# Sixteen columns in each tile's last group, short-term sums on ScalarE and TensorE, and a reordered start and end

## The chip, the cores and the metric

The kernel runs on one core of one Trainium2 chip. The metric is the device time of an execution in microseconds (us). Five engines share the work: TensorE (PE; its weight loads are listed as PEld), VectorE (DVE), ScalarE (ACT), GpSimd (POOL) and SyncE (SP), which here only issues transfers.

## The reference

For 2048 users with 200 history items of 128 numbers each, an attention over the items, a sum over the last few items and a gate between the two give one vector for each user, which is normalised:

```python
mean_hist = (hist_items * maskf[..., None]).sum(1) / (maskf.sum(1, keepdims=True) + 1e-06)
q = mean_hist @ Wq.T
scores = einsum('bd,btd->bt', q, hist_items @ Wk.T) * scale + log(decay + 1e-12)   # masked: -inf
long_term = einsum('bt,btd->bd', softmax(scores), hist_items @ Wv.T)
short_term = (hist_items * lk[..., None]).sum(1) / denom      # lk: the last 5 of the first cnt items
user = g * short_term + (1.0 - g) * long_term                 # g: a sigmoid of popularity and age
return (user - mu) / sqrt(var + 1e-05) * ln_gamma + ln_beta
```

All numbers are float32. `hist_items` has 210 MB and is read once.

## The kernel before, in words

**Tiling.** 32 users make a group (two chunks of 16, index `c`), four groups make a tile of 128 users; there are 64 groups and 16 tiles. A group's items lie in one of six slots of `x`, as 128 partitions (16 users by 8 blocks of time) by 2 chunks by `J` = 25 columns by 128. SyncE loads a group in two pieces as soon as its slot is free.

**The order.** Each engine has its program written out by hand, a loop `step(i)` over the groups; semaphores tie the engines together. The place of a step is `i % 4`: 0 is a tile's first group, 3 its last. In step `i`

- TensorE sums group `i+1` under its mask (`masked_sums`, into `sums_ps`), turns these sums (`turn_sums`, into `turn_ps`), makes the queries of group `i+1` (`queries`), and between them does the attention sums of group `i-2` (`attention_sums`, into `attn_ps`) in three parts. In even steps it turns attended sums (L721), in place 3 it projects a tile (`project_values`, L731).
- ScalarE copies what TensorE has left (`copy_sums` L521, `copy_mean` L528, `copy_query` L536), and between these copies it sums products (`sum_products`, L487): chunk 1 of group `i-1`, then chunk 0 of group `i`, one instruction for a column, each followed by a read of the accumulator.
- GpSimd makes those products (`multiply`, L376: the columns from 14 to 24 of a chunk times the query, 11 columns), the mask weights of group `i+2` (L387; VectorE makes them for each tile's first group), and three indirect transfers a tile (`fetch_gate_values` in place 2, `fetch_windows` in place 3). It has two buffers of products, one for each chunk, so a product waits until ScalarE has summed the same chunk of the group before.
- VectorE scores the first 14 columns of each chunk by itself (`score`, L836; `SV = [14, 14]`), and between scores does the softmax of group `i-1` (`add_logs` L861 waits for ScalarE's sums), the attention weights (L892), the closing of a tile (`close`, in place 0 of two tiles later) and in place 1 the five steps of `short_term` (L1060, L1065): window item times its gate, added up, into `short_sb`.

`upto(n)` in VectorE's step emits scores up to the n-th column. Four times in the program, at steps 3 and 4, 19 and 20, 35 and 36, 51 and 52, VectorE also makes a batch of gates.

**The start** counts the masks (L924), makes scales (L930, L933), takes the logarithm of the decay (ScalarE), marks the masked entries (`mark_logs`, L976) and turns all logarithms by TensorE (`turn_logs`, seven parts; `copy_turned_logs` copies the odd ones by ScalarE, the even ones by VectorE).

## Time and profile before

| | |
|---|---|
| median of 3 runs | 611.55 us (609.97 to 611.83) |
| the profiled execution's own time | 612.65 us |
| its span in the profile | 610.7 us, mean granted TensorE clock 0.973 |
| busy, of the span | DVE 569.2, POOL 535.8, PE 530.6, ACT 528.6, PEld 344.0 us |
| moved by the transfers | 220.07 MB, mean 360 GB/s |

Busy time of an engine is the time in which at least one of its instructions runs. An instruction's length in the timeline can overlap the next one of the same engine, so what one more costs is the distance from its start to the next start. TensorE's matmuls on float32 leave two records each. The granted clock is given as a share of 2.4 GHz: 0.50 in a stretch means 1.2 GHz all through it.

### The profile page before, as it was taken

Reading aid. Unit: us, or ns where it says so; the run is one execution under the profiler, and the core shown is the slowest. Engines: PE = TensorE matmul, PEld = TensorE weight load, DVE = VectorE, ACT = ScalarE, POOL = GpSimd, SP = SyncE. Lnnn points to the kernel's source line nnn. Section 1 sums busy time; section 2 is a strip of 40 time slices with the busy share of each in tenths; the row PEclk is TensorE's granted clock in tenths of the full one; section 3 lists DMA queues with packets and bytes.
Section 4 is the critical chain, followed back from the end, with each engine's and each line's share of the span. In section 5 each row is a group of like instructions: output and inputs, shape, how many; then the busy total and the mean of one; then the engine's idle time right before and its main releaser. Section 6 shows DMA issues by size and latency. Waiting matters only on the chain.

```text
span 610.7 us, 24785 instructions
## 1 busy us (share of the span) xinstructions
PE 530.6 (87%) x7744; PEld 344.0 (56%) x7744; DVE 569.2 (93%) x4547; ACT 528.6 (87%) x3164; POOL 535.8 (88%) x247
## 2 busy tenths in 40 slices
PE   0678898998989889898989998898998988999956
PEld 0445565665656555565656565565666555566634
DVE  6688899998999999899998999999999999999994
ACT  3388889988999998899989899889989988999993
POOL 5689899998899989899997999899999997989970
PEclk9988899998999999899999999899999998999998
DMA  8999999999999999899998999899999998999300
GB/s 285 405 413 409 401 408 407 381 399 351 398 372 395 414 376 390 335 400 374 400 408 337 404 379 374 333 412 404 371 403 378 398 385 339 405 384 405 148 25 9
DMA packets 42034, 220.07 MB, mean 360 GB/s; under 512 B 5168, under 2 KB 7856, under 8 KB 41776
## 3 DMA queue, kind: packets, MB, share of 16 engines
q1 hardware_dynamic: 36144, 211.80, 87.7%
q0 software_dynamic: 2304, 5.33, 2.3%
q10 hardware_dynamic: 3456, 1.38, 0.9%
q8 instruction: 61, 1.00, 0.6%
q14 instruction: 69, 0.57, 0.2%
HBM read 217.44 MB, written 1.05 MB: 358 GB/s over the span
## 4 chain that ended last, share of the span: by engine, by line
POOL 44%; PE 17%; ACT 17%; issue 11%; DVE 9%; DMA 1%; POOLq 0%; ACTq 0%; DVEq 0%
POOL products L376 31%; ACT products L487 12%; PE attn_ps L625 7%; POOL mask_w L387 6%; DVE unused_v L836 4%; PE query_ps L666 3%; PE sums_ps L625 3%; POOL age_win L402 3%; POOL window L414 2%; PE turn_ps L655 2%; POOL pop_win L402 2%; ACT attended L506 2%; PE turn_ps L721 1%; ACT sums_sb L521 1%; DMA alpha<-n_L_rec_decay_alpha_dram 1%
## 5 line engine op out<-in xcount | busy, mean ns | idle before, releaser
L376 POOL TENSOR_TENSOR products<-x,query_sb 128x1408 f32<-128x1408 f32 x128 | 409.1, 3207 | 38.6 <-ACT products L487 35.2
L487 ACT ACTIVATE products<-products 128x128 f32<-128x128 f32 x1408 | 413.9, 298 | 29.0 <-POOL products L376 28.8
L836 DVE CUSTOM_DVE_ANT_0 unused_v<-x,query_ps 128x128 bf16<-128x128 f32 x1792 | 416.8, 283 | 3.8 <-ACT query_sb L536 3.8
L487 ACT ACTIVATION_READ_ACCUMULATOR products<-products 128x1 f32 x1408 | 268.2, 190 | 0.0
L625 PE MATMUL attn_ps<-x,attn_w 128*32 128x256 f32 (+1 forms) x3328 | 231.0, 386 | 14.1 <-DVE attn_w L892 13.0
L625 PE MATMUL sums_ps<-x,mask_w 128*32 128x256 f32 (+1 forms) x3328 | 198.5, 378 | 1.9 <-issue 1.1
L625 PEld LDWEIGHTS sums_ps<-x,mask_w 128*32 128x32 f32 (+1 forms) x3328 | 124.3, 110 | 61.9 <-issue 5.5
L836 DVE DVE_READ_ACCUMULATOR2_ANT raw<- 128x1 f32 x1792 | 153.4, 86 | 0.0
L625 PEld LDWEIGHTS attn_ps<-x,attn_w 128*32 128x32 f32 (+1 forms) x3328 | 103.2, 110 | 80.9 <-DVE attn_w L892 22.0
L387 POOL TENSOR_TENSOR mask_w<-marks,own 128x800 f32<-128x800 f32 x49 | 76.2, 1555 | 5.2 <-DVE marks L812 4.9
L655 PE MATMUL turn_ps<-pick,sums_sb 128*128 128x32 f32 x256 | 40.4, 281 | 40.4 <-ACT sums_sb L521 39.9
L655 PEld LDWEIGHTS turn_ps<-pick,sums_sb 128*128 128x128 f32 x256 | 33.4, 190 | 68.9 <-ACT sums_sb L521 67.3
L892 DVE TENSOR_TENSOR attn_w<-exps,vector_ps 128x800 f32<-128x800 f32 x64 | 63.1, 986 | 0.9 <-ACT exps L498 0.8
L666 PEld LDWEIGHTS query_ps<-qk,mean_t 128*128 128x128 f32 x256 | 35.9, 203 | 27.9 <-ACT mean_t L528 16.4
L666 PE MATMUL query_ps<-qk,mean_t 128*128 128x128 f32 x256 | 48.8, 317 | 1.0 <-ACT mean_t L528 1.0
L521 ACT ACTIVATE sums_sb<-sums_ps,scales 128x256 f32<-128x256 f32 x64 | 29.5, 461 | 10.1 <-PE sums_ps L625 10.1
L536 ACT ACTIVATE query_sb<-query_ps 128x256 f32<-128x256 f32 x64 | 24.6, 384 | 15.1 <-PE query_ps L666 11.5
L861 DVE CUSTOM_DVE_ANT_0 raw<-raw,vector_ps 128x25 f32<-128x25 f32 x128 | 18.0, 180 | 18.6 <-ACT products L487 18.5
L721 PE MATMUL turn_ps<-pick,attended 128*128 128x32 f32 x256 | 34.5, 279 | 0.7 <-ACT attended L506 0.7
L721 PEld LDWEIGHTS turn_ps<-pick,attended 128*128 128x128 f32 x256 | 31.0, 191 | 2.0 <-ACT attended L506 0.9
L528 ACT ACTIVATE mean_t<-turn_ps 128x256 f32<-128x256 f32 x64 | 24.0, 375 | 5.3 <-PE turn_ps L655 4.3
L402 POOL DMA_INDIRECT pop_win<-n_r_hist_popularity_dram,row_idx x16 | 15.8, 990 | 6.7 <-DVE row_idx L967 4.3
(118 smaller groups left out, 344.9 us busy)
## 6 DMA issues: line engine op xcount, KB each, us to landing
x<-in_r_hist_items_dram SPq DMA_DIRECT2D x64, 1664.0 KB, 8.0
x<-in_r_hist_items_dram SPq DMA_DIRECT2D x64, 1536.0 KB, 11.8
x<-in_r_hist_age_hours_dram SPq DMA_DIRECT2D x1, 1600.0 KB, 9.8
out_dram<-result ACTq DMA_DIRECT2D x16, 64.0 KB, 4.4
attn_w<-in_r_hist_mask_dram SPq DMA_DIRECT2D x1, 400.0 KB, 5.3
pop_win<-n_r_hist_popularity_dram,row_idx POOLq DMA_INDIRECT x16, 5.7
age_win<-in_r_hist_age_hours_dram,row_idx POOLq DMA_INDIRECT x16, 5.7
window<-in_r_hist_items_dram,row_idx POOLq DMA_INDIRECT x16, 7.4
```

The costliest lines, as they stand in the source:

```text
L376: nc.gpsimd.tensor_tensor(products[c][:, :, :], x[g.const % X_SLOTS][:, c, SV[c]:J, :], query_sb[g.const % 2][:, c:c + 1, :].to_broadcast( ...
L387: nc.gpsimd.tensor_tensor(mask_w[g.const % 2][:, :, :, :].rearrange("p c j b -> p (c j) b"), marks[:, first:first + CHUNKS, :].rearrange(" ...
L402: nc.gpsimd.indirect_dma_start(out=values[:, k.const, :], out_offset=None, in_=source[:, :], in_offset=bass.IndirectOffsetOnAxis(ap=row_id ...
L487: ins = nc.scalar.activation(products[c][:, j, :], products[c][:, j, :], ACT.Copy, accum_out=raw[g.const % 2][:, c, SV[c] + j:SV[c] + j + 1])
L521: nc.scalar.activation(sums_sb[:, :, :].rearrange("p s d -> p (s d)"), sums_ps[:, 0:2 * D], ACT.Copy, scale=scales[:, g.const:g.const + 1] ...
L536: nc.scalar.activation(query_sb[g.const % 2][:, :, :].rearrange("p c d -> p (c d)"), query_ps[g.const % 2][:, 0:CHUNKS * D], ACT.Copy).the ...
L625: ins = nc.tensor.matmul(out[at:at + USERS_PER_CHUNK * size, 0:D * size], weights[:, c, j:j + size, :].rearrange("p j b -> p (j b)"), x[g. ...
L655: mm = pe.matmul(mean_t_ps, sums_sb[:, s, :], pick[:, s, :, :].rearrange("p c b -> p (c b)"), start=(s == 0), stop=(s == 1))
L666: mm = pe.matmul(query_ps[g.const % 2][:, D * c:D * (c + 1)], users.rearrange("p b t -> p (b t)"), qk[:, :], start=True, stop=True)
L721: mm = pe.matmul(attended_t_ps[:, at:at + GROUP], attended[:, g.const % 2, s, :], pick[:, s, :, :].rearrange("p c b -> p (c b)"), start=(s ...
L836: ins = nc.vector.tensor_tensor_reduce(unused_v[:, UNUSED_BLOCK * (block % UNUSED_BLOCKS) + at, :], x[g.const % X_SLOTS][:, c, j, :], quer ...
L892: nc.vector.tensor_tensor(attn_w[:, g.const % 2, :].rearrange("p (j b) -> p j b", b=USERS_PER_CHUNK), exps[g.const % 2][:, :, :].rearrange ...
```

## The change

Three things change.

1. In the last group of each tile (place 3) VectorE scores 16 columns of each chunk and not 14 (`SV_LAST`). GpSimd multiplies, and ScalarE sums, 9 columns of a chunk there and not 11. The four added scores stand at the end of VectorE's step, behind the attention weights.
2. The short-term sums leave VectorE. ScalarE weighs the five window items in place (`weigh_window`, place 1), TensorE adds them with the identity as weights into `turn_ps` (`sum_window`, place 2), and ScalarE's copy of the turned attended sums in place 3 takes both halves, 256 columns and not 128, into `tile_sb`.
3. The ends. The first mask load is split; the counts `cnt`, `cnt_eps` and `inv_eps` lie in PSUM and not in SBUF; `mark_logs` is in two parts; TensorE turns parts 0 and 1 of the logarithms between the halves of the first masked sums; the copies of the turned logarithms move. At the end, tile 14 is closed behind the last attention weights.

```diff
 SV = [14, 14]
+SV_LAST = [16, 16]
...
+    def vector_columns(g):
+        return SV_LAST if g.const % GROUPS_PER_TILE == GROUPS_PER_TILE - 1 else SV
...
-        cnt_q = sb("cnt_q", [P, 3, USERS_PER_CHUNK])
-        cnt, cnt_eps, inv_eps = [cnt_q[:, n, :] for n in range(3)]
...
+        cnt, cnt_eps, inv_eps = [vector_ps[:, 448 + USERS_PER_CHUNK * n:448 + USERS_PER_CHUNK * (n + 1)] for n in range(3)]
...
-                nc.gpsimd.tensor_tensor(products[c][:, :, :], x[g.const % X_SLOTS][:, c, SV[c]:J, :],
-                                        query_sb[g.const % 2][:, c:c + 1, :].to_broadcast([P, SP_[c], D]), ALU.mult)\
+                first = vector_columns(g)[c]
+                nc.gpsimd.tensor_tensor(products[c][:, 0:J - first, :], x[g.const % X_SLOTS][:, c, first:J, :],
+                                        query_sb[g.const % 2][:, c:c + 1, :].to_broadcast([P, J - first, D]), ALU.mult)\
                     .then_inc(products_ready, 1)
...
             def copy_attended_t(k):
                 act.wait_ge(attended_turned, k.times(GROUPS_PER_TILE, GROUPS_PER_TILE))
+                act.wait_ge(window_summed, k.times(1, 1))
                 if k.due(1):
                     act.wait_ge(long_ready, k.times(1))
-                nc.scalar.activation(attended_t[:, :], attended_t_ps, ACT.Copy).then_inc(attended_copied, 1)
+                    act.wait_ge(user_ready, k.times(1))
+                nc.scalar.activation(tile_sb[:, :, :].rearrange("p n u -> p (n u)"), tile_ps, ACT.Copy).then_inc(attended_copied, 1)
...
+            def weigh_window(k, first, end):
+                if first == 0:
+                    act.wait_ge(window_loaded, k.times(16, 16))
+                    act.wait_ge(gates_ready, 2 * batch_of(k.const) + 2)
+                for w in range(first, end):
+                    ins = nc.scalar.activation(window[:, w, :], window[:, w, :], ACT.Copy,
+                                               scale=gate_win[:, k.const, w:w + 1])
+                if end == WINDOW:
+                    ins.then_inc(window_weighted, 1)
...
                 if behind:
                     exponentials(i - 1)
+                if place == 1 and (i - 5).inside(0, GROUPS):
+                    weigh_window((i - 5).per(GROUPS_PER_TILE), 0, WINDOW)
...
+            def sum_window(k):
+                pe.wait_ge(window_weighted, k.times(1, 1))
+                if k.due(1):
+                    pe.wait_ge(attended_copied, k.times(1))
+                for w in range(WINDOW):
+                    mm = pe.matmul(short_ps, ident[:, :], window[:, w, :], start=(w == 0), stop=(w == WINDOW - 1))
+                mm.then_inc(window_summed, 1)
...
                 if ahead:
                     masked_sums(i + 1, 0)
                     masked_sums(i + 1, 1)
+                if i.const % GROUPS_PER_TILE == 2 and (i - 6).inside(0, GROUPS):
+                    sum_window((i - 6).per(GROUPS_PER_TILE))
...
             masked_sums(Step(0), 0)
+            turn_logs(0)
+            turn_logs(1)
             masked_sums(Step(0), 1)
             turn_sums(Step(0))
             queries(Step(0))
-            for n in range(4):
-                turn_logs(n)
+            turn_logs(2)
+            turn_logs(3)
...
-                for w in range(WINDOW):
-                    if short:
-                        short_term(ks, w)
-                    upto(19 + w)
...
                 if behind:
                     build_attention_weights(d)
+                upto(sum(vector_columns(i)))
+
+                for part in range(5) if finish and not load else ():
+                    close(kf, part)
...
-            mark_logs()
+
+            mark_logs(0, TURNS[1][1])
+            mark_logs(TURNS[1][1], J)
+            copy_turned_logs(0)
             run_steps(step, 0, GROUPS + 5)
```

Three places show how the instructions stand. The first is TensorE's program in a step of place 2; `sums_ps<-x,mask_w` are the masked sums of the next group, `attn_ps<-x,attn_w` is the first part of the attention sums, `turn_ps<-pick,sums_sb` is `turn_sums`. Before:

```order
L625 MATMUL sums_ps<-x,mask_w 32x256 x24
L625 MATMUL sums_ps<-x,mask_w 16x128 x2
L625 MATMUL attn_ps<-x,attn_w 32x256 x8
L655 MATMUL turn_ps<-pick,sums_sb 128x32 x2
L625 MATMUL attn_ps<-x,attn_w 32x256 x8
```

And with the change:

```order
L657 MATMUL sums_ps<-x,mask_w 32x256 x24
L657 MATMUL sums_ps<-x,mask_w 16x128 x2
L764 MATMUL turn_ps<-window,ident 128x128 x5
L657 MATMUL attn_ps<-x,attn_w 32x256 x8
L687 MATMUL turn_ps<-pick,sums_sb 128x32 x2
```

Five matmuls of 128x128 stand between the masked sums and the attention sums, ahead of `turn_sums`.

The second is ScalarE's program across places 1 and 2, from the copy of the queries on; `products,raw<-products` are the column sums, and the transfer stores a finished tile. Before:

```order
L536 ACTIVATE query_sb<-query_ps 128x256
L487 ACTIVATE products,raw<-products 128x128 x3
L498 ACTIVATE exps<-raw 128x50
L548 DMA out_dram<-result 128x128
L487 ACTIVATE products,raw<-products 128x128 x5
```

And with the change:

```order
L554 ACTIVATE query_sb<-query_ps 128x256
L503 ACTIVATE products,raw<-products 128x128 x3
L514 ACTIVATE exps<-raw 128x50
L562 ACTIVATE window<-window,gate_win 128x128 x5
L576 DMA out_dram<-result 128x128
L503 ACTIVATE products,raw<-products 128x128 x5
```

The weighing of the window stands behind the exponentials and ahead of the last column sums of place 1.

The third is GpSimd's program from the end of place 2 to the end of place 3; `products<-x,query_sb` is `multiply`, 1408 being 11 columns and 1152 being 9. Before:

```order
L376 TENSOR_TENSOR products<-x,query_sb 128x1408 x2
L414 DMA window<-in_r_hist_items_dram,row_idx 128x640
L387 TENSOR_TENSOR mask_w<-marks,own 128x800
L376 TENSOR_TENSOR products<-x,query_sb 128x1408 x2
```

And with the change:

```order
L391 TENSOR_TENSOR products<-x,query_sb 128x1408
L391 TENSOR_TENSOR products<-x,query_sb 128x1152
L429 DMA window<-in_r_hist_items_dram,row_idx 128x640
L402 TENSOR_TENSOR mask_w<-marks,own 128x800
L391 TENSOR_TENSOR products<-x,query_sb 128x1152
L391 TENSOR_TENSOR products<-x,query_sb 128x1408
```

Only the two products of the tile's last group are shorter; nothing changes its place.

## Rows read from the trace of the kernel before

**Rows 1.** Busy time by engine in stretches between window fetches, a tile each (tile 0 on).
```profile
core 0: us, PE busy (x) PEld busy (x) DVE busy (x) ACT busy (x) POOL busy (x), PEclk, DMA share, GB/s
59.77:94.99 35.22, 32.17 (x476) 21.16 (x468) 32.63 (x268) 30.93 (x191) 31.89 (x13) 0.95 1.01 403
94.99:129.63 34.64, 31.71 (x486) 20.95 (x482) 34.50 (x287) 32.23 (x198) 32.92 (x14) 1.00 1.00 394
129.63:165.86 36.23, 33.57 (x487) 21.63 (x482) 33.80 (x280) 32.25 (x198) 32.91 (x15) 0.95 0.96 379
...
200.48:236.27 35.79, 32.39 (x488) 20.52 (x482) 35.18 (x291) 32.79 (x200) 32.94 (x14) 1.00 0.99 387
```

**Rows 2.** Waits of the whole span: who waited, on whom, sum, times, longest.
```profile
PE turn_ps L655 <- ACT sums_sb L521: 39.9, 36, 1.8
POOL products L376 <- ACT products L487: 35.2, 31, 3.1
```

**Rows 3.** Timeline of TensorE, 104 to 144 us: start, length, instruction, count, idle before.
```profile
104.69 0.63 PE L655 MATMUL turn_ps<-pick,sums_sb 128*128 128x32 f32 x4 [1.69 <-ACT sums_sb L521]
...
106.25 0.71 PE L666 MATMUL query_ps<-qk,mean_t 128*128 128x128 f32 x4
106.89 1.27 PE L625 MATMUL attn_ps<-x,attn_w 128*32 128x256 f32 x20
...
121.45 0.63 PE L655 MATMUL turn_ps<-pick,sums_sb 128*128 128x32 f32 x4 [0.99 <-ACT sums_sb L521]
...
139.33 0.63 PE L655 MATMUL turn_ps<-pick,sums_sb 128*128 128x32 f32 x4 [1.69 <-ACT sums_sb L521]
...
141.94 2.35 PE L625 MATMUL attn_ps<-x,attn_w 128*32 128x256 f32 x20
```

**Rows 4.** Busy time by engine in one stretch at the lower clock; columns as in group 1.
```profile
141.00:144.40 3.40, 3.40 (x28) 2.08 (x28) 3.40 (x28) 2.85 (x19) 2.16 (x1) 0.50 0.76 309
```

**Rows 5.** Timeline of GpSimd in the tile from 94.99 us.
```profile
109.59 3.23 POOL L376 TENSOR_TENSOR products<-x,query_sb 128x1408 f32<-128x1408 f32 x1 [1.05 <-ACT products L487]
...
120.86 0.98 POOL L402 DMA_INDIRECT pop_win<-n_r_hist_popularity_dram,row_idx  x1 [0.16 <-issue]
...
123.11 6.36 POOL L376 TENSOR_TENSOR products<-x,query_sb 128x1408 f32<-128x1408 f32 x2
129.63 0.98 POOL L414 DMA_INDIRECT window<-in_r_hist_items_dram,row_idx  x1 [0.16 <-issue]
...
132.15 6.37 POOL L376 TENSOR_TENSOR products<-x,query_sb 128x1408 f32<-128x1408 f32 x2
```

**Rows 6.** Timeline of ScalarE in the same tile.
```profile
128.99 0.29 ACT L487 ACTIVATE products<-products 128x128 f32<-128x128 f32 x1
...
129.28 0.25 ACT L513 ACTIVATE attended_t<-turn_ps 128x128 f32<-128x128 f32 x1
129.44 0.46 ACT L521 ACTIVATE sums_sb<-sums_ps,scales 128x256 f32<-128x256 f32 x1
```

**Rows 7.** Timeline of VectorE in a short-term step.
```profile
114.98 0.35 DVE L1060 TENSOR_SCALAR vector_ps<-window,gate_win 128x128 f32<-128x128 f32 x1
115.24 0.28 DVE L836 CUSTOM_DVE_ANT_0 unused_v<-x,query_ps 128x128 bf16<-128x128 f32 x1
...
115.44 0.35 DVE L1065 SCALAR_TENSOR_TENSOR vector_ps<-window,gate_win,vector_ps 128x128 f32<-128x128 f32 x1
```

**Rows 8.** Timeline of all engines at the start.
```profile
9.88 2.86 POOL L396 TENSOR_SCALAR attn_w<-attn_w 128x3200 uint8<-128x3200 uint8 x1
11.64 1.12 DVE L930 TENSOR_SCALAR cnt_q<-cnt_q 128x16 f32<-128x16 f32 x1
...
12.67 2.57 DVE L933 TENSOR_SCALAR attended<-cnt_q,result 128x16 f32<-128x16 f32 x8
...
17.18 0.16 DVE L954 TENSOR_SCALAR user_sb<-max_ps 128x16 f32<-128x16 f32 x1
```

**Rows 9.** Timeline of TensorE at the end.
```profile
604.83 1.08 PE L721 MATMUL turn_ps<-pick,attended 128*128 128x32 f32 x8 [0.70 <-ACT attended L506]
```

More of the change, by code:

```diff
@@ L485, in sum_products @@
                     act.wait_ge(products_ready, g.times(CHUNKS, c + 1))
-                for j in range(first, end):
+                start = vector_columns(g)[c]
+                for j in range(first, min(end, J - start)):
                     ins = nc.scalar.activation(products[c][:, j, :], products[c][:, j, :], ACT.Copy,
-                                               accum_out=raw[g.const % 2][:, c, SV[c] + j:SV[c] + j + 1])
-                if end == SP_[c]:
+                                               accum_out=raw[g.const % 2][:, c, start + j:start + j + 1])
+                if first < J - start <= end:
                     ins.then_inc(scored_a, 1)
@@ L585, in step @@
                 if load:
-                    sum_products(i, 0, 9, SP_[0])
+                    sum_products(i, 0, rest, SP_[0])
             log_decay()
+            copy_turned_logs(1)
             copy_sums(Step(0))
@@ L591, in _ @@
             copy_query(Step(0))
-            copy_turned_logs(1)
             sum_products(Step(0), 0, 0, 4)
@@ L662, in queries @@
                 if g.due(1, -1):
-                    pe.wait_ge(scored_v, g.times(SCORED, -SCORED))
+                    pe.wait_ge(scored_v, scored_before(g - 1))
                 for c in range(CHUNKS):
@@ L729, in project_values @@
                 if k.due(1):
-                    pe.wait_ge(short_sums, k.times(WINDOW + 1))
-                pe.matmul(long_ps, attended_t[:, :], wv_t[:, :], start=True, stop=True).then_inc(long_ready, 1)
+                    pe.wait_ge(user_ready, k.times(1))
+                pe.matmul(long_ps, attended_t, wv_t[:, :], start=True, stop=True).then_inc(long_ready, 1)
             def step(i):
@@ L832, in score @@
                     dve.wait_ge(query_copied, g.times(1, 1))
-                block, at = divmod(g.times(sum(SV), sum(SV[:c]) + j), UNUSED_BLOCK)
+                block, at = divmod(UNUSED_BLOCK * scored_before(g) + sum(vector_columns(g)[:c]) + j, UNUSED_BLOCK)
                 if at == 0 and block >= UNUSED_BLOCKS:
@@ L1115, in step @@
                 place = i.const % GROUPS_PER_TILE
-                short, ks = place == 1 and (i - 5).inside(0, GROUPS), (i - 5).per(GROUPS_PER_TILE)
                 finish, kf = place == 0 and (i - 8).inside(0, GROUPS), (i - 8).per(GROUPS_PER_TILE)
@@ L1123, in upto @@
                     nonlocal at
-                    for column in range(at, min(n, sum(SV))) if load else ():
-                        score(i, int(column >= SV[0]), column - SV[0] * (column >= SV[0]))
-                    at = n
+                    columns = vector_columns(i)
+                    for column in range(at, min(n, sum(columns))) if load else ():
+                        score(i, int(column >= columns[0]), column - columns[0] * (column >= columns[0]))
+                    at = max(at, n)
                 if place == 2 and (i - 6).inside(0, GROUPS):
@@ L1148, in step @@
                 if i.const == 0:
-                    upto(11)
-                    copy_turned_logs(2)
-                for part in range(5):
+                    upto(18)
+                    copy_turned_logs(4)
+                for part in range(5) if load else ():
                     if finish:
```

100 lines of the change are left out of this document (50 added, 50 removed).

## The prediction

> **What bounds the kernel now.** I first cut the span at the window fetches, one a tile, and read the busy time of each engine between them [rows 1]. The reader is to see two kinds of tile. A plain one takes 34.64 us at full clock; six of the fifteen stretches from 59.77 to 590.43 us (together 530.66, so 35.38 on average) have a clock of 0.95 and take up to 36.2; three are longer since VectorE makes gates there (35.79 at full clock, with 35.18 of it busy). And in a plain tile no engine stands out: POOL 32.92, ACT 32.23, PE 31.71, DVE 33.80 (in the tile from 129.63 us), with the DMA share at 1.00. A tile lasts only 0.84 us longer than its busiest engine works. So the question is which chain sets the 34.64, and what the low clock costs.
>
> The waits say that the engines wait for one another in a ring: TensorE for ScalarE's sums, GpSimd for ScalarE's column sums [rows 2]. No wait for a load of x stands there. The ring closes as follows in the timelines. GpSimd waits once in the tile, 1.05 us, at the first product of place 1 [rows 5], then works on to 135.3, the end of the first product of the pair at 132.15, chunk 1 of place 3: 25.8 us. ScalarE starts its place 0 only then, works through 22 column sums and its copies, and so lets GpSimd begin place 1: the 34.64 leave 8.8 for that. A product can run ahead of its sum by one group only, so each step costs the larger of what GpSimd and ScalarE need for it. Place 0 is set by ScalarE, the others by GpSimd.
>
> TensorE idles where ScalarE's copy of the sums is late: 1.69 us at 104.69 in place 0, 0.99 at 121.45 in place 2, 1.69 again at 139.33 in the next place 0 [rows 3]. Behind this last one the clock falls: the twenty records at 141.94 take 2.35 us where the twenty at 106.89 take 1.27 [rows 3], and 141.0 to 144.4 us lie at 0.50, the 1.2 GHz level [rows 4]. In that stretch the share of the transfers drops to 0.76, so a fall is felt everywhere. A tile with a fall is 36.23 - 34.64 = 1.6 us longer. I looked at all six: each fall stands a little behind an idle time of 1.7 to 1.8 us of TensorE in or just ahead of place 0; others, as that at 104.69, pass without a fall.
>
> **The change part by part, for each tile.**
>
> GpSimd: a product takes 3.19 us for 11 columns (two in 6.37) [rows 5], so 0.29 a column; two products of 9 columns save 4 x 0.29 = 1.16. POOL goes to 31.8.
>
> ScalarE: a column sum costs 0.29 from its start to the next [rows 6]; four fewer save 1.2. Weighing the window is five copies of 128 columns. The trace has no such copy with a scale from SBUF to SBUF; the nearest below is the copy of the turned sums, 0.16 likewise, the nearest above a column sum with its accumulator read, 0.29 [rows 6]. I take 0.16, since there is no accumulator to read: 0.8 (up to 1.5). The wider copy costs some 0.2 (0.46 against 0.25 for the two forms [rows 6]). Net -0.2, but moved: place 3's and place 0's sums get shorter by 0.6 each, place 1 longer by 0.8.
>
> VectorE: a short-term step costs 0.26 between two scores, the next score 0.20 [rows 7]. Five steps leave, -1.3, four scores come, +0.8: DVE goes from 33.80 to 33.3. Gate tiles go from 35.18 to 34.7.
>
> TensorE: five matmuls of 128 columns on 128x128 weights. The queries are two such and cost 106.89 - 106.25 = 0.64 [rows 3], so five cost 1.6. PE goes from 31.71 to 33.3. They stand ahead of `turn_sums` in place 2, just where 0.99 us is idle; the other 0.6 delays `turn_sums`, behind which ScalarE's `copy_mean` and then the queries wait. ScalarE has that in place 2, where GpSimd needs 8.8 us (two products, and 2.4 with the two indirect transfers up to 123.11 [rows 5]) and ScalarE about 8.1. The new wait of `sum_window` for the weighing has some 2 us in hand: the weighing would end near 117.5, the masked sums of place 2 near 119.3.
>
> The ring, step by step, the larger of GpSimd and ScalarE: place 0 8.2 (ScalarE's 8.8, less 0.6), place 1 8.4 (ScalarE lacks the deviation and the copy of attended sums there, an estimated 1.1 to 1.2 of the 8.8, and gets 0.8; GpSimd has two products and a mask, 7.9), place 2 8.8, place 3 7.9 (GpSimd: two products and the 2.5 from 129.63 to 132.15, 9.0 with its issue, less 1.16). That is 33.3 where it was 34.6. So the ring is no longer above the rest; it lies level with three others at 33.3: DVE, PE, and the transfers, which moved 403 GB/s in the first tile, at a share of 1.01 [rows 1]; a tile's 34.64 x 394 = 13.6 MB would take 33.9 at that rate. With four bounds level I allow 0.65 for their waits on each other, less than the 0.84 of today: 33.95. Bounds: 33.4 (no waits) and 34.6 (nothing gained).
>
> The clock: with the ring shorter, ScalarE reaches the sums of place 0 some 1.7 us earlier, and the 0.99 in place 2 is filled. TensorE would be idle 0.6 us in a tile and not 2.9, so I expect no falls. The Trainium skill (TensorE: Matmul & The Clock Gate, "HAM oscillation") says that waits between bursts of matmuls throttle the clock; the falls behind the idle times agree. It also says ("A second HAM failure mode") that frequent short idles between groups of matmuls do it too. By this rule the falls would stay though the long gap goes; that is rival 1.
>
> Twelve plain tiles at 33.95 and three with gates at 34.7 + 0.4 = 35.1 make 512.7, which is 18.0 less than 530.7.
>
> The start: the scales chain, L930 and L933, takes 1.12 and 2.57 us, where a like one that reads PSUM takes 0.16 [rows 8]. L930 ends as GpSimd's L396 does, at 12.74. In PSUM the nine would take 9 x 0.1 to 0.16, so TensorE may begin 0 to 2.6 earlier. Against this the first masked sums now have the turns of eight columns (about 1.07) between their halves, and their second half needs the load of x. On the other side a copy of logarithms leaves step 0. I take 1.0 for the first products, and place 3's first product in tile 0 gives 0.6: -1.6 ahead of 59.77. The Trainium skill (SBUF — State Buffer, on the shared port pair) says that a VectorE copy or tensor_scalar in a two-port mode and a GpSimd operation lock each other out for a whole instruction; the end of L930 agrees. By the rule the full 2.6 would come at that point.
>
> The end: behind the last fetch, product and sums of 9 columns save 0.58 + 0.58. But the last `sum_window` stands behind the last attention sums, ahead of the turn that waits 0.70 us for ScalarE's copy [rows 9], so 1.6 adds 0.9 at full clock. Net -0.2. Closing tile 14 later is free: VectorE waited there for ScalarE anyway, and if that cover were gone it would cost its 1.2.
>
> Sum: 18.0 + 1.6 + 0.2 = 19.8, from the execution's own 612.65: 592.9. That execution lies 1.1 above the median. I say 593.
>
> **The rivals.** (1) The falls stay. TensorE has then no slack to take them, each costs 1.6; six give 9.6: 602.5. For it: other idle times than the long one exist; against: all six falls had the long one ahead. (2) The transfers are the bound. The share is at 0.99 to 1.00 in the 34.64 tiles; if it means that they can't go faster, plain tiles stay at 34.6 and those with gates at 35.8, while the falls go: 522.6, so -8.1 - 1.8: 602.7. For it: the share; against: 403 GB/s in the first tile, and no wait for x in the list of waits. (3) Other side: TensorE at 33.3 is the bound and the clock falls not six times but twice a tile, since `sum_window` moves the idle time rather than fills it. Two falls add 3.2: 36.5 a tile, 15 x (36.5 - 35.38) = +16.8, less 1.8: 627. It decides from 1.5 falls a tile on (33.3 + 1.5 x 1.6 = 35.7, +0.3% with the ends' gain). Against: PE idle falls, not rises. (4) The change moves work between level engines and nothing comes of it, ring and falls as they are but for the ends: 611.
>
> **How the numbers follow.** Forecast 0.60 (its own range 587 to 599, by 33.5 to 34.35 a plain tile), rival 1 0.15, rival 2 0.13, rival 3 0.04, rival 4 0.08. The range takes the forecast's and the two at 602 to 603: 587 to 604. A measurement here tells 0.3% (1.8 us) from no change. Faster: the first three, 0.88, and a bit of rival 4: 0.90; same 0.05; slower 0.05.
>
> **What would show it.** Right: tiles of 33.7 to 34.3 us between window fetches; PE and DVE both near 33.3 busy; the clock at 1.00 in nearly all; the wait of `turn_sums` for `sums_sb` well below 39.9 us; GpSimd's wait for ScalarE moved to place 1 and 2. The five matmuls 1.6 us, the five copies 0.8. First product at 25, not 26.11. Wrong: stretches at 0.50 that remain (rival 1); waits of TensorE for loads of x (rival 2); copies at 0.3 each, which put ScalarE's place 1 at 9.1 and the ring at 34.0; a start no earlier, as the half of the masked sums waits for x.

## The result, and the profile after

The changed kernel takes 604.68 us (median of 4 runs, 604.0 to 604.94), beside 611.37 (609.97 to 611.83) for the kernel before in the same measurement: ratio 0.9882, 95% interval 0.9856 to 0.9908. Run again beside its variants it gave 604.06 (0.9876, 0.9839 to 0.9914). So it is faster by 1.2%, and not by the 3% of the forecast; 604.68 lies just outside the range of 587 to 604. The profiled execution took 604.0, its span 602.2 against 610.7.

The stretches between window fetches, after. They answer to [rows 1]; the first column is the stretch and its length, then the busy time of each engine, the granted clock, the share and the rate of the transfers.
```profile
core 0: us, PE busy (x) PEld busy (x) DVE busy (x) ACT busy (x) POOL busy (x), PEclk, DMA share, GB/s
57.65:92.63 34.98, 32.98 (x504) 22.68 (x496) 33.47 (x292) 32.19 (x193) 31.78 (x15) 1.00 1.01 412
92.63:127.29 34.66, 33.03 (x500) 22.07 (x494) 33.49 (x283) 32.62 (x195) 31.81 (x14) 1.00 1.01 405
127.29:161.96 34.67, 33.02 (x500) 22.06 (x494) 33.43 (x283) 32.62 (x195) 31.82 (x15) 1.00 1.00 393
...
196.64:232.49 35.85, 33.23 (x500) 21.94 (x492) 34.44 (x297) 32.80 (x196) 31.82 (x14) 1.00 0.98 380
...
511.69:545.75 34.06, 32.95 (x502) 22.05 (x494) 33.64 (x285) 32.73 (x195) 29.92 (x12) 1.00 0.99 398
```
Two things are to be seen. The clock stands at 1.00 in all fifteen stretches, where six had 0.95 before. And a plain tile takes 34.67 (the last two, in which GpSimd has fewer fetches to make, 34.06), where one at full clock took 34.64 [rows 1]: the 2 + 2 columns and five VectorE steps that were taken off bought nothing there. The busy times came out nearly as forecast (PE 33.0 for 33.3, DVE 33.4 for 33.3, POOL 31.8 for 31.8, ACT 32.6 for 32.0), so no engine's own work explains the 34.67. The transfers don't either: the first tile has 412 GB/s, and TensorE waits for x in two places only.

The account over the span: fetch to fetch, fifteen tiles take 522.2 where they took 531.6 (-9.5, nearly all of it the six clock falls at 1.6 each); the first fetch starts at 57.65 and not at 58.78 (-1.1); from the last fetch to the end 22.4 us and not 20.3 (+2.1). The sum is -8.5. (The 59.77 at which the prediction let its first tile begin is the end of that fetch; its 530.7 leaves that 1.0 us out.) The two ends are those of one execution: the same kernel profiled again (after_again) had its first fetch at 56.54 and 21.4 us behind its last.

The waits of the whole span, after; the first two rows answer to [rows 2].
```profile
PE turn_ps L687 <- ACT sums_sb L539: 30.2, 44, 2.8
POOL products L391 <- ACT products L503: 42.3, 36, 2.1
ACT products L503 <- POOL products L391: 22.8, 31, 3.3
```
TensorE's wait for the sums is shorter, but GpSimd's for ScalarE grew from 35.2 to 42.3. GpSimd's timeline in the second tile says where, beside [rows 5].
```profile
106.35 3.22 POOL L391 TENSOR_TENSOR products<-x,query_sb 128x1408 f32<-128x1408 f32 x1 [0.73 <-ACT products L503]
109.53 1.55 POOL L402 TENSOR_TENSOR mask_w<-marks,own 128x800 f32<-128x800 f32 x1
111.04 3.21 POOL L391 TENSOR_TENSOR products<-x,query_sb 128x1408 f32<-128x1408 f32 x1
115.72 3.19 POOL L391 TENSOR_TENSOR products<-x,query_sb 128x1408 f32<-128x1408 f32 x1 [1.48 <-ACT products L503]
```
The second wait, 1.48 us ahead of place 2's first product, was not there in the tile of [rows 5]. What stood in ScalarE's way is in its timeline (answering to [rows 6]).
```profile
97.81 0.31 ACT L503 ACTIVATE products<-products 128x128 f32<-128x128 f32 x1 [0.45 <-POOL products L391]
...
113.30 0.23 ACT L514 ACTIVATE exps<-raw 128x50 f32<-128x50 f32 x1
113.44 1.55 ACT L562 ACTIVATE window<-window,gate_win 128x128 f32<-128x128 f32 x5
...
124.54 0.31 ACT L503 ACTIVATE products<-products 128x128 f32<-128x128 f32 x1 [0.81 <-POOL products L391]
```
The next instruction starts at 114.90, so the five weighing copies hold ScalarE for 1.46 us, 0.29 each and not 0.16. And behind them, at 124.54, ScalarE in turn waits 0.81 for GpSimd. The copies make GpSimd late, and GpSimd's lateness is then ScalarE's idle time. The ring by its own rows: place 0 8.5 us (97.81 to 106.3), place 1 9.4 (to 115.7), place 2 8.8 and place 3 7.9 as forecast; sum 34.6.

TensorE's timeline in the same tile, beside [rows 3].
```profile
101.44 0.63 PE L687 MATMUL turn_ps<-pick,sums_sb 128*128 128x32 f32 x4 [0.15 <-ACT sums_sb L539]
...
111.34 0.71 PE L698 MATMUL query_ps<-qk,mean_t 128*128 128x128 f32 x4
...
116.00 1.38 PE L764 MATMUL turn_ps<-window,ident 128*128 128x128 f32 x10
117.31 1.07 PE L657 MATMUL attn_ps<-x,attn_w 128*32 128x256 f32 x16
119.39 0.63 PE L687 MATMUL turn_ps<-pick,sums_sb 128*128 128x32 f32 x4 [1.01 <-ACT sums_sb L539]
```
The five matmuls hold TensorE for 1.31 us (forecast 1.6). They did not fill place 2's gap: it is 1.01 where it was 0.99, for ScalarE, held up by the copies, is late with the sums there (with the copies taken out, in no_weigh below, the tile from 91.96 has no gap in place 2). The gap that did shrink is place 0's, the first line, from 1.69 to 0.15; a gap of 0.46 stands in place 3, where it was 0.16. No fall of the clock follows any of them.

### The profile page after: what moved, and what is told of

It is laid out like the page before. It is cut to its first block and busy times, and to the rows that moved or that the text cites. A ratio compares the mean times of both kernels' runs of the same rounds, so it can differ in the third digit from the quotient of the medians.

```text
span 602.2 us, 25156 instructions
## 1 busy us (share of the span) xinstructions
PE 542.4 (90%) x7904; PEld 360.2 (60%) x7904; DVE 556.7 (92%) x4597; ACT 534.4 (89%) x3116; POOL 518.1 (86%) x247
## 3 DMA queue, kind: packets, MB, share of 16 engines
q10 hardware_dynamic: 3456, 1.38, 0.8%
## 5 line engine op out<-in xcount | busy, mean ns | idle before, releaser
L391 POOL TENSOR_TENSOR products<-x,query_sb 128x1408 f32<-128x1408 f32 (+1 forms) x128 | 391.4, 3068 | 47.9 <-ACT products L503 42.3
L882 DVE CUSTOM_DVE_ANT_0 unused_v<-x,query_ps 128x128 bf16<-128x128 f32 x1856 | 426.2, 282 | 3.9 <-ACT query_sb L554 3.7
L503 ACT ACTIVATE products<-products 128x128 f32<-128x128 f32 x1344 | 394.9, 298 | 22.8 <-POOL products L391 22.8
L503 ACT ACTIVATION_READ_ACCUMULATOR products<-products 128x1 f32 x1344 | 255.9, 190 | 0.0
L657 PE MATMUL attn_ps<-x,attn_w 128*32 128x256 f32 (+1 forms) x3328 | 228.0, 381 | 7.9 <-DVE attn_w L938 7.8
L882 DVE DVE_READ_ACCUMULATOR2_ANT raw<- 128x1 f32 x1856 | 155.5, 84 | 0.0
L687 PEld LDWEIGHTS turn_ps<-pick,sums_sb 128*128 128x128 f32 x256 | 33.4, 190 | 59.2 <-ACT sums_sb L539 57.6
L698 PEld LDWEIGHTS query_ps<-qk,mean_t 128*128 128x128 f32 x256 | 33.7, 192 | 26.5 <-issue 13.6
L698 PE MATMUL query_ps<-qk,mean_t 128*128 128x128 f32 x256 | 46.1, 303 | 1.0 <-ACT mean_t L546 1.0
L562 ACT ACTIVATE window<-window,gate_win 128x128 f32<-128x128 f32 x80 | 24.9, 388 | 0.0
```

What stands on the lines that cost most here:

```text
L391: nc.gpsimd.tensor_tensor(products[c][:, 0:J - first, :], x[g.const % X_SLOTS][:, c, first:J, :], query_sb[g.const % 2][:, c:c + 1, :].to_ ...
L503: ins = nc.scalar.activation(products[c][:, j, :], products[c][:, j, :], ACT.Copy, accum_out=raw[g.const % 2][:, c, start + j:start + j + 1])
L562: ins = nc.scalar.activation(window[:, w, :], window[:, w, :], ACT.Copy, scale=gate_win[:, k.const, w:w + 1])
L657: ins = nc.tensor.matmul(out[at:at + USERS_PER_CHUNK * size, 0:D * size], weights[:, c, j:j + size, :].rearrange("p j b -> p (j b)"), x[g. ...
L687: mm = pe.matmul(mean_t_ps, sums_sb[:, s, :], pick[:, s, :, :].rearrange("p c b -> p (c b)"), start=(s == 0), stop=(s == 1))
L698: mm = pe.matmul(query_ps[g.const % 2][:, D * c:D * (c + 1)], users.rearrange("p b t -> p (b t)"), qk[:, :], start=True, stop=True)
```

## The experiments

Each was compared with the kernel before on its own chip, where that had medians of 614.33 us (no_weigh, weigh_place2, cols14, short_on_vector), 611.83 (columns_alone, copy_prices and the two with one row) and 611.27 (the rest). So times from different chips are compared by their ratios and not by the us; where one run only was made, its profile is what counts. "Plain" tiles are those without gates.

**1. no_weigh: the weighing copies taken out.**
```
-                for w in range(first, end):
-                    ins = nc.scalar.activation(window[:, w, :], window[:, w, :], ACT.Copy,
+                for w in range(first, 1):
+                    ins = nc.scalar.activation(window[:, w, 0:1], window[:, w, 0:1], ACT.Copy,
```


> ScalarE weighs one number of the window instead of five items, so the short-term part of the output is not weighed; all waits stay. Theory R (the ring of GpSimd and ScalarE sets the tile: ScalarE's places 0 and 1, GpSimd's places 2 and 3): place 1 goes from 9.4 to about 8.0 us, the ring to 33.3, a plain tile to 33.4 to 33.8 (PE 33.0, DVE 33.3 busy), the time to 588 to 593 us. Rival D (the transfers of x, at a share of 1.00, set 34.67): a plain tile stays at 34.6, the time at 603 to 605.

Measured: 597.77 us, span 596.0. Two tiles between fetches, the same columns as above:
```profile
91.96:125.36 33.40, 32.94 (x500) 22.06 (x493) 33.40 (x284) 31.48 (x191) 31.81 (x14) 1.00 1.02 412
...
158.82:193.98 35.16, 33.22 (x502) 21.36 (x494) 34.43 (x291) 31.89 (x193) 31.89 (x15) 1.00 1.00 399
```
The second and third tile take 33.40 and 33.46. The one narrow copy that is left costs 0.19 from its start to the next, so 1.27 went from place 1 and 1.25 from the tile. The figure is that of theory R, but R's 33.3 was a ring without the copies; the prediction's 33.3 had 0.8 for them in it. VectorE has no more room either: it is busy all 33.40. From the fourth tile on it does not last, and the 588 to 593 us of theory R did not come; plain tiles take 34.0 to 35.2 (12 plain ones: mean 34.33). The list of waits says why:
```profile
PEld sums_ps L657 <- DMA x<-in_r_hist_items_dram: 26.4, 26, 2.0
```
26 waits for x, where the changed kernel has 2 (1.9 us). So 33.4 is too fast for the loads.

**2. weigh_place2: the same copies, at the start of place 2.**
```
+                if place == 2 and (i - 6).inside(0, GROUPS):
+                    weigh_window((i - 6).per(GROUPS_PER_TILE), 0, WINDOW)
                 if behind:
                     sum_products(i - 1, 1, 0, 3)
...
-                if place == 1 and (i - 5).inside(0, GROUPS):
-                    weigh_window((i - 5).per(GROUPS_PER_TILE), 0, WINDOW)
```


> The five weighing copies stand at the start of ScalarE's place 2 instead of near the end of place 1. R: place 1 falls to 8.0, place 2 rises from GpSimd's 8.8 to ScalarE's 8.1 + 1.5 = 9.6, so a tile gets 0.7 shorter: 33.9, and the time 593 to 596. D: no change, 603 to 605. A third, that only ScalarE's total load counts: no change either.

Measured: 597.78 us (596.77 to 598.05, 4 runs), ratio 0.9752 (0.97 to 0.9805), span 596.3.
```profile
126.51:160.59 34.08, 32.95 (x502) 22.07 (x494) 33.44 (x281) 32.74 (x195) 31.85 (x15) 1.00 1.01 400
```
ScalarE does the same work (32.74 busy), but plain tiles take 34.08 to 34.11 for most of the run (34.75 at most; mean of the twelve 34.20). That is 0.2 more than theory R had. Its timeline starts the copies at almost the same moment as in the changed kernel, yet behind place 1's last two sums of chunk 0 instead of ahead of them, so GpSimd is let go before them, not after:
```profile
113.83 1.56 ACT L562 ACTIVATE window<-window,gate_win 128x128 f32<-128x128 f32 x5
...
131.70 0.31 ACT L503 ACTIVATE products<-products 128x128 f32<-128x128 f32 x1 [0.41 <-POOL products L391]
```
The 0.81 of waiting for GpSimd in place 2 is gone, used by the copies. Of the kernels that do all of the work this one has the lowest ratio, clear of the changed kernel's 0.9876 (0.9839 to 0.9914).

**3. copy_prices: what a copy costs.** Four series of five behind the last store.
```
+            for w in range(5):
+                nc.scalar.activation(products[0][:, w, :], window[:, 0, :], ACT.Copy, scale=gate_win[:, 0, 0:1])
...
+                nc.scalar.activation(products[0][:, 5 + w, :], window[:, 0, :], ACT.Copy)
...
+                nc.scalar.activation(products[1][:, w, :], query_ps[0][:, 0:D], ACT.Copy)
...
+                nc.scalar.activation(products[1][:, 5 + w, :], query_ps[0][:, 0:D], ACT.Copy, scale=gate_win[:, 0, 0:1])
```


> The changed kernel with four series of five ScalarE copies of 128x128 behind its last store, one after the other: SBUF to SBUF with a scale per partition (the form of the weighing), SBUF to SBUF without it, PSUM to SBUF without it, PSUM to SBUF with it. Theory (the source decides): 0.29 start to start for both SBUF series, 0.16 to 0.25 for both PSUM series. Rival (the scale per partition decides): 0.29 for both series with it, 0.16 to 0.25 for both without. Second rival: all four 0.29, and the 0.16 read off the trace of before was the start of a copy beside the one before it in a mixed sequence. In all about 7 us more than the changed kernel.

ScalarE's timeline behind the end (start, length of the five together):
```profile
600.80 1.57 ACT L635 ACTIVATE products<-window,gate_win 128x128 f32<-128x128 f32 x5 [1.98 <-DMA out_dram<-result]
602.27 1.09 ACT L637 ACTIVATE products<-window 128x128 f32<-128x128 f32 x5
603.27 0.91 ACT L639 ACTIVATE products<-query_ps 128x128 f32<-128x128 f32 x5
604.06 1.41 ACT L641 ACTIVATE products<-query_ps,gate_win 128x128 f32<-128x128 f32 x5
```
From the starts: 1.47 / 5 = 0.294 with the scale per partition from SBUF, 0.200 without it, 0.158 from PSUM without it. The last series has no successor; one of its copies is 0.393 long on average, so its starts lie (1.41 - 0.393) / 4 = 0.25 apart. So neither theory alone holds: the scale costs 0.09 from SBUF and 0.10 from PSUM, the source 0.04. The row of 0.16 was the right price for another form, a plain copy out of PSUM. (The one run took 607.49 us, its tiles as the changed kernel's.)

**4. plain_copies: the changed kernel, its copies without the scale.**
```
-                    ins = nc.scalar.activation(window[:, w, :], window[:, w, :], ACT.Copy,
-                                               scale=gate_win[:, k.const, w:w + 1])
+                    ins = nc.scalar.activation(window[:, w, :], window[:, w, :], ACT.Copy)
```


> The changed kernel, its five copies per tile kept in place 1 but without the scale per partition (the short-term sums are then unweighted, so the output is not the reference's). The series of copies gave 0.294 with that scale and 0.200 without. Theory (each copy is five more pieces of ScalarE's ring, at its start-to-start price): 5 x 0.094 = 0.47 less a tile, plain tiles 34.67 - 0.47 = 34.2, in all 604.5 - 7 = 597 to 598. Rival (the copies' place, not their length, makes the 34.67): 34.6 still.

Measured: 598.56 us, span 596.8; nine of the plain tiles take 34.20 to 34.23:
```profile
127.10:161.31 34.21, 33.03 (x500) 22.08 (x494) 32.98 (x279) 32.17 (x196) 31.80 (x15) 1.00 1.00 399
```
The copies' 0.47 less are 0.46 less in the tile. In place 1 their length goes into the tile one for one.

**5. place2_one_row and no_weigh_one_row: fewer bytes.** Both fetch one row of the window and not five, from the second tile on.
```
+                size = WINDOW if k.const == 0 else 1
                 nc.gpsimd.indirect_dma_start(
-                    out=window[:, :, :].rearrange("p w d -> p (w d)"), out_offset=None, in_=rows[:, :, :],
+                    out=window[:, 0:size, :].rearrange("p w d -> p (w d)"), out_offset=None, in_=rows[:, :, :],
```


> Weighing at the start of place 2, and of the window only one of its five rows is fetched from the second tile on (the other rows hold the first tile's values, so the output is not the reference's): 262 KB fewer to move a tile, 2% of what the rings carry. Theory (transfers of x are the bound at 34.1 us a tile): plain tiles 34.1 - 0.6 = 33.4 to 33.6, waits for x shrink. Rival (the ring of products and sums is at 34.1 by itself): tiles stay at 34.05 to 34.15, waits for x shrink to nothing.

> Only one narrow copy in place of the five weighing copies, and of the window only one row fetched from the second tile on (output not the reference's). Theory (with the copies gone the transfers are the bound): the tiles that took 34.1 to 35.3 with the whole fetch come down by about 0.6 each, mean of plain tiles 33.5 to 33.7, 590 to 593 in all. Rival (something else than bytes holds x back, as the time at which its slots are set free): mean stays at 34.3 and 597.8.

Measured: 595.92 and 589.48 us. With the weighing in place 2 nothing moves in most tiles, though the waits for x shrink from 14.5 us to 1.4; without it the plain tiles come down from a mean of 34.33 to 33.74, and seven of the twelve lie at 33.41 to 33.50:
```profile
126.35:160.44 34.09, 32.96 (x502) 22.05 (x494) 33.44 (x281) 32.74 (x195) 31.88 (x15) 1.00 1.00 393
```
```profile
158.86:192.29 33.43, 32.94 (x500) 21.39 (x493) 33.43 (x284) 31.55 (x191) 31.83 (x14) 1.00 1.01 401
```
So at 34.1 the ring is still the bound, and the few tiles of up to 34.75 there were the loads'; at 33.4 the loads are it. Of the first pair of expectations the rival held, of the second the theory, a little low (a mean of 33.5 to 33.7). The transfers were a bound as the prediction's rival 2 had it, but not at 34.6: with all bytes the plain tiles averaged 34.33 in no_weigh and 34.20 in weigh_place2.

**6. columns_alone and short_on_vector: the change in parts.** The first is the kernel before with 16 columns in place 3 and nothing else (`SV_LAST` and `vector_columns` of the diff above, with the counts of scores that hang on them); the second is the changed kernel with its short-term sums given back to VectorE:
```
+                for w in range(WINDOW):
+                    if short:
+                        short_term(ks, w)
+                    upto(19 + w)
```


> The kernel before with the 16 + 16 columns in place 3 and nothing else of the change: short-term sums on VectorE, start and end as before. Theory (columns keep the clock up, VectorE with all its 34.44 us is then the bound, and the changed start is worth its own 2.1 us): plain tiles 34.4, gate tiles 37.0, no clock falls in the tiles, first fetch of windows at about 59.8, in all 2 us above the kernel with 16 columns and the new ends (606.75), so 608.9. Rival (the start's gain is given back later, or the clock falls come back without the new start): start worth nothing, 606.8, or falls in the plain tiles and 611 again.

> As the changed kernel, with the short-term sums back on VectorE (16 columns and the ends stay). R: the ring is 33.2, but VectorE has 33.4 + 1.3 = 34.7 to do, so a plain tile is 34.8 to 35.0 and the time 604 to 609, with the clock as in the changed kernel, since place 0's long idle time goes with the shorter products. D: 34.6 and 603. If the low clock returns, it was TensorE's filled idle time in place 2 that kept it up, and the time is some 8 us more.

Measured: columns_alone 606.34 us (605.45 to 607.59, 6 runs), ratio 0.9919 (0.9892 to 0.9945). short_on_vector 606.75 (606.0 to 607.38, 6 runs), ratio 0.9907 (0.9869 to 0.9945). A plain tile of the second:
```profile
126.52:160.96 34.44, 32.27 (x490) 20.55 (x483) 34.44 (x286) 31.44 (x190) 31.80 (x15) 1.00 1.00 397
```
VectorE works all 34.44 us of it: this is its bound with four more columns and the short-term sums. So most of the gain, 0.8 of 1.2%, comes with the columns alone. The new start is worth 1.1 at the first fetch (57.55 against 58.69) in this pair, and nothing that the ratios can tell in the whole. Over all profiles it varies more than that: with the old start the first fetch lies at 58.69 and 58.78, with the new one at 56.54 to 58.57 (eleven executions, split_fill left out). Moving the sums takes VectorE's bound away, 34.44 and 37.0 in tiles with gates, and puts the ring's 34.67 and 35.85 there; its ratio (0.9882 against 0.9907) is within the intervals, and tile by tile it is worth 2.0 us in fifteen tiles (522.2 against 524.2).

In columns_alone five tiles still show a clock of 0.95, where its theory had none, and no tile of short_on_vector does. It costs nothing: a tile of 35.15 at 0.95 is followed by one of 33.72, together twice 34.44, since VectorE goes on at its pace. What differs is not the idle time: TensorE waits in place 2 for VectorE's attention weights, equally long in both. Behind the first of these lines the clock falls (0.64 in the stretch from 190 to 194 us), behind the second, of short_on_vector, it does not:
```profile
187.67 1.07 PE L636 MATMUL attn_ps<-x,attn_w 128*32 128x256 f32 x16 [1.64 <-DVE attn_w L903]
```
```profile
186.50 1.07 PE L652 MATMUL attn_ps<-x,attn_w 128*32 128x256 f32 x16 [1.64 <-DVE attn_w L931]
```

**7. cols14: the changed kernel without the extra columns.**
```
-SV_LAST = [16, 16]
+SV_LAST = [14, 14]
```


> As the changed kernel with 14 columns in the last group too. R: GpSimd's place 3 is 1.16 longer and ScalarE's place 0 0.6, so a plain tile goes from 34.67 to about 36.4 and the time to about 631. Rival L (the busiest engine's load and a fixed loss set the tile): ScalarE then has about 33.8 busy, POOL 33.0, VectorE 32.5, so 34.7 to 35.2 and 605 to 613.

Measured: 643.21 us, span 641.4, clock 0.952.
```profile
94.94:131.02 36.08, 33.02 (x492) 22.07 (x492) 32.67 (x272) 33.70 (x204) 32.91 (x15) 1.00 0.98 380
131.02:168.66 37.64, 34.59 (x492) 22.84 (x492) 32.67 (x272) 33.78 (x203) 32.92 (x14) 0.95 0.94 362
```
Without the columns the moved sums make the kernel 5% slower: the ring is at 36.08 (theory R had 36.4), TensorE's gap in place 0 is 1.57 where the changed kernel has 0.15, and the clock falls in fourteen of fifteen tiles. These falls, 1.6 each, are what lies between R's 631 us and the 643 measured. In the change the two parts pay for one another.

**8. place2_fill and split_fill: can more be had?** The first fills TensorE's idle time at the end:
```
+                if i.const == GROUPS:
+                    pe.wait_ge(attended_copied, TILES - 1)
+                    for n in range(14):
+                        pe.matmul(short_ps, ident[:, :], wv_t[:, :], start=True, stop=True)
```


> Weighing at the start of place 2, and at the end 14 matmuls of 128x128 into a region that nobody reads any more, in TensorE's idle 4.17 us before the attention sums of group 62. Theory (TensorE fell to 1.2 GHz in that idle time and did those 52 matmuls in 5.21 us): with the filling 3.0 us, all behind it 2.0 to 2.2 earlier, tiles as before at 34.1, in all 595.5. Rival (the filling delays the attention sums, or what follows waits for VectorE's attn_w of group 63 or for ScalarE): 597 to 598.5.

Measured: 598.49 us (597.36 to 599.15, 6 runs), ratio 0.9781 (0.9744 to 0.9818), no better than without, and the rival's number. TensorE at the end, without the filling (weigh_place2) and with it:
```profile
579.92 5.21 PE L657 MATMUL attn_ps<-x,attn_w 128*32 128x256 f32 x52 [4.17 <-DVE attn_w L938]
...
586.19 2.89 PE L657 MATMUL attn_ps<-x,attn_w 128*32 128x256 f32 x50
```
```profile
575.58 3.29 PE L783 MATMUL turn_ps<-wv_t,ident 128*128 128x128 f32 x28
579.90 3.00 PE L657 MATMUL attn_ps<-x,attn_w 128*32 128x256 f32 x52 [1.04 <-DVE attn_w L942]
584.24 0.28 PE L744 MATMUL max_ps<-exps,own 128*32 128x25 f32 x4 [1.33 <-DVE vector_ps L1106]
...
585.45 2.89 PE L657 MATMUL attn_ps<-x,attn_w 128*32 128x256 f32 x50
```
The clock holds and the sums take 3.00 instead of 5.21, but the denominators behind them then wait 1.33 for VectorE's closing of a tile: 2.21 gained, 0.74 left over at the next attention sums, and less than the runs can tell in the whole.

The second keeps the filling and splits the weighing, three copies in place 2 and two in place 3; it also puts GpSimd's window fetch behind its second product of place 3, so more than one thing changes:
```
+                if place == 3 and (i - 7).inside(0, GROUPS):
+                    weigh_window((i - 7).per(GROUPS_PER_TILE), 3, WINDOW)
...
-                if i.const % GROUPS_PER_TILE == 2 and (i - 6).inside(0, GROUPS):
-                    sum_window((i - 6).per(GROUPS_PER_TILE))
+                if i.const % GROUPS_PER_TILE == 3 and (i - 7).inside(0, GROUPS):
+                    sum_window((i - 7).per(GROUPS_PER_TILE))
```


> As the kernel with the filling, and of the weighing copies three at the start of place 2 and two at the start of place 3; the window's matmuls go to place 3, and GpSimd's window fetch behind its second products there. Ring theory: ScalarE has 0.62 of slack in place 2 and 0.47 in place 0, so 33.42 + 0.26 + 0.11 = 33.8 a plain tile. Transfers theory: with the whole window fetched the tiles of the kernel without weighing took 34.1 to 35.2 from the fourth on, so this one stays at 34.1 to 34.3 with more waits for x, and 595 to 597 in all.

Measured: 618.19 us (614.87 to 619.49, 12 runs), ratio 1.0089 (1.0059 to 1.0119): slower than the kernel before. Both theories failed: one counted ScalarE's slack, the other the transfers, and neither the chain.
```profile
129.11 1.38 PE L766 MATMUL turn_ps<-window,ident 128*128 128x128 f32 x10
```
```profile
130.58 0.38 ACT L531 ACTIVATE tile_sb<-turn_ps 128x256 f32<-128x256 f32 x1 [1.08 <-issue]
```
TensorE does the window's sum in place 3 only behind the masked sums, and ScalarE's copy of the two turned tiles, which has column sums queued behind it, waits there, 20.5 us in the whole run. What of the loss is the fetch's new place, no run tells. Plain tiles are at 34.76, and with the clock falling again 36.3.

**9. after_again: the changed kernel itself.**

> The changed kernel itself once more, beside its variants on the same chip: 604.5 (603.5 to 605), tiles 34.67, attention sums of group 62 in 4.5 to 5.7 us.

Measured: 604.06 us (601.87 to 605.52, 6 runs), ratio 0.9876 (0.9839 to 0.9914), span 600.1, its tiles at the ring's pace 34.65 to 34.70. The attention sums of group 62 took 4.69.

## Why the prediction was wrong

The direction, the vanished falls of the clock and the busy times were right; the plain tile was forecast at 33.95 and came out at 34.67. The span gained 8.5 us where 19.8 were forecast: 8.5 of the 11.3 that are missing are in the tiles (a gain of 9.5 for 18.0), 2.8 in the ends (a loss of 1.0 for a gain of 1.8).

**The step that failed: the weighing copy at 0.16.** The prediction has "I take 0.16, since there is no accumulator to read". A scale per partition has a price of its own: 0.294 a copy, 1.46 for five and not 0.8. The upper bound (1.5) was right; the choice between the bounds was by a reason that no row bore out. The prediction's last part named "copies at 0.3 each, which put ScalarE's place 1 at 9.1 and the ring at 34.0": the sign to look for was right, the term in the sum was not. no_weigh and plain_copies show that what the copies take in place 1 is in the tile one for one (1.27 for 1.25, 0.47 for 0.46). With 34.0 for the ring, and the 0.65 for waits, the same sum gives 34.65 a plain tile and 12 x 0.7 = 8.4 us more in the whole, some 601. That this is so near the measured 34.67 is partly luck, as the next paragraph shows. Tiles with gates, forecast at 35.1, took 35.85, 35.85 and 35.25.

**Place 0 and 1, the rest of the error.** Of the ring's 1.3 above the forecast 0.66 is the copies. Place 0 came out at 8.5 for 8.2, and place 1 has 0.3 more than the copies explain; ScalarE's waits of 0.16 for the queries, one in each of the two places, are part of it. No run sets these two apart further. On the other side the 0.65 that the prediction added for the "waits on each other" of four level bounds was not there: in places 0 and 1 ScalarE waits for nothing else once it has begun, in places 2 and 3 GpSimd has only the small pauses at its indirect transfers. So 0.65 too much stood against 0.64 too little.

**The place of the copies was not weighed at all.** The prediction asked how long they take, but not which of ScalarE's instructions stand behind them. At the end of place 1 they stand ahead of the last two column sums of chunk 0, for which GpSimd waits; two sums later they do not, and 0.6 us a tile is gained with the same work (weigh_place2). ScalarE's own idle time for GpSimd in place 2, 0.81, was where they belonged.

**The clock.** Right: the six falls went, and the 9.6 us they held is the whole gain of the tiles. The reason was half right. The idle time ahead of the falls, in place 0, shrank as forecast, and the columns did that: cols14, the same kernel without them, has 1.57 there again, and falls in fourteen tiles. But the matmuls of `sum_window` did not fill place 2's gap, which stayed at 1.0. Nor are the columns enough by themselves: columns_alone waits 1.64 for VectorE in place 2 and has five falls. Short_on_vector waits as long and has none, so why the clock falls behind one gap of 1.6 us and not behind another stays open; behind the gaps of up to 1.02 us in the changed kernel's fifteen tiles it never fell. The Trainium skill (TensorE: Matmul & The Clock Gate, "A second HAM failure mode") tells of a kernel in which frequent short idles between groups of matmuls made the clock fall and rise again and again; gaps of 0.15 to 1.02 us did not do that in these tiles.

**The transfers.** Rival 2 gave 602.7 and looked right by its number, for a tile that stays at 34.6. Its mechanism is not what happened: TensorE waits for x twice in the whole run, and the same loads allowed 34.20 on average and 34.1 in many tiles in weigh_place2. They are the next bound, and were met as soon as the copies were out of the way.

**The start.** Right at TensorE's first instruction, too large behind it. The chain that reads PSUM takes 0.18 for 1.12 and 1.22 for 2.57 [rows 8]:
```profile
7.38 3.49 DVE L965 TENSOR_REDUCE vector_ps<-attn_w 128x16 f32<-128x3200 uint8 x1
9.13 2.86 POOL L411 TENSOR_SCALAR attn_w<-attn_w 128x3200 uint8<-128x3200 uint8 x1
10.90 0.18 DVE L971 TENSOR_SCALAR vector_ps<-vector_ps 128x16 f32<-128x16 f32 x1
10.99 1.22 DVE L974 TENSOR_SCALAR attended<-vector_ps,result 128x16 f32<-128x16 f32 x8
```
```profile
28.05 1.71 PE L657 MATMUL sums_ps<-x,mask_w 128*32 128x256 f32 x28 [0.93 <-DMA x<-in_r_hist_items_dram]
```
TensorE begins at 13.04 and not 15.99, 2.95 earlier. Of this 0.75 lies ahead of the chain, where the mask load is split: the count (L965) starts at 7.38 and not 8.13. The other 2.2 are the chain's, within the forecast's 0 to 2.6. By the rule of the Trainium skill (SBUF — State Buffer, "Who interferes with whom"), that GpSimd and a VectorE operation which both need the shared port pair block each other, the prediction would have had the full 2.6. The trace agrees with its direction: L971 takes 0.18 in the middle of GpSimd's L411 (9.13 to 11.99), where L930 ended only with the like instruction, L396 [rows 8]. By the second group TensorE stands and waits for x, the first product starts at 25.30 (forecast 25, before 26.11), and 1.1 is left at the first window fetch (forecast 1.6; 2.2 in after_again).

**The end.** Forecast -0.2, measured +2.1 (+1.2 in after_again). The extra matmuls of `sum_window` are there as described (1.38, of which some 0.5 shows). The rest was not foreseen:
```profile
585.43 5.65 PE L657 MATMUL attn_ps<-x,attn_w 128*32 128x256 f32 x52 [4.17 <-DVE attn_w L938]
...
592.14 2.89 PE L657 MATMUL attn_ps<-x,attn_w 128*32 128x256 f32 x50
```
Behind 4.17 us of idle time the attention sums of group 62 run partly at the lower clock (0.50 in the stretch from 586 to 590 us), 5.65 us; the same 52 records take 3.00 at full clock. The kernel before had it too, with 4.46, so 1.2 of the 2.1 is this. After_again had 4.69 in the same place, so its size varies from run to run of one kernel; place2_fill shows that it is the idle time, and that little of it can be had back.

## What to carry to other kernels

Where engines form a ring, sum the ring place by place and ask of each added instruction which of the engine's own instructions stand behind it and who waits for them: the same five copies cost 0.6 us a tile more ahead of two column sums than behind them. A price from the nearest row holds only for the same form; where a form is new (here a scale per partition), plan with the upper bound, or see what the forecast becomes with it. And a bound taken away shows the next one close behind: plain tiles of 34.67, then 34.1, then 34.3 on average with waits for x, then 33.4 with fewer bytes, where VectorE is busy all the time.

## What the runs showed of the hardware

- A ScalarE copy of 128x128 f32 costs, start to start, 0.158 us from PSUM and 0.200 from SBUF; with a scale per partition 0.294 from SBUF and some 0.25 from PSUM, an estimate from the lengths of that series (copy_prices). The form from SBUF with the scale costs as much as a column sum with its accumulator read (0.29).
- A matmul of 128x128 on 128 columns of f32 leaves two records and costs 0.26 in a series of five (1.31 in all), 0.24 in a series of fourteen (3.29 / 14); the pair of queries, 0.64, was 0.32 each.
- After idle times of TensorE of 4.13 to 4.64 us at the end of the span, 52 attention records took 4.46 to 5.65 us in eleven executions of ten kernels; 3.00 with the idle time filled (place2_fill), and 3.00 behind 2.44 us of it (columns_alone).
- A fall of the clock costs 1.6 us in a tile where the ring is the bound (36.23 for 34.64 before, 37.64 for 36.08 in cols14), and nothing where VectorE is (35.15 and 33.72 for twice 34.44 in columns_alone).
- A gap of 1.64 us in TensorE's work was followed by a fall of the clock in some tiles of columns_alone and in none of short_on_vector; gaps of up to 1.02 us were followed by none in the changed kernel's fifteen tiles.
